# Channel sums of one half of the channels on ScalarE in place of VectorE block statistics

## The diff under test

For the first half of the channels (`o` = 0) ScalarE now sums, over each block of 448 pixels, x - m and (x - m)^2, where m is the channel's mean at the norm before; each is one activation with an accumulated output. The norm before stores -m. VectorE keeps the block statistics of the second half. At the last norm VectorE reduces the 28 block sums of either kind, scales them and forms mean and variance by five small instructions where one aggregation stood. The four constants move to the head of the file.

```diff
+GT = 7
+STEPS = TILES // GT
+GN = GT * P
+HALVES = GN // BN
...
-    def __init__(self, nc, k, ctx, sem, tag, turn, ps):
+    def __init__(self, nc, k, ctx, sem, tag, turn, ps, first=None):
...
-        for t in range(CT):
+        if self.first is not None:
+
+            sums, less = self.first, self.k.less_mean
+            step(nc.vector.tensor_reduce(out=sums[:], in_=self.k.about[:], op=ALU.add, axis=AX.X))
+            step(nc.vector.tensor_scalar(sums[:], sums[:], 1.0 / N, None, ALU.mult))
+            step(nc.vector.tensor_tensor(self.agg[:, 0, 0:1], sums[:, 0:1], less[:], ALU.subtract))
+            step(nc.vector.tensor_tensor(self.agg[:, 0, 1:2], sums[:, 0:1], sums[:, 0:1], ALU.mult))
+            step(nc.vector.tensor_tensor(self.agg[:, 0, 1:2], sums[:, 1:2], self.agg[:, 0, 1:2], ALU.subtract))
+        for t in range(0 if self.first is None else 1, CT):
             step(nc.vector.bn_aggr(self.agg[:, t, :], self.k.bn[:, t, :, :]))
...
         step(nc.vector.tensor_copy(small["ga"][:], self.rstd[:]))
+        if self.first is None:
+            step(nc.vector.tensor_scalar(self.k.less_mean[:], self.agg[:, 0, 0:1], -1.0, None, ALU.mult))
...
+        apart = sb("apart", [P, 2, BN])
+        moments_done = sem("fin_moments")
...
+                def moments(s, p, h):
+
+                    for j in range(HALVES):
+                        act.wait_ge(y_read, s * 4 + j + 1)
+                        if s > 0 or j > 0:
+                            act.wait_ge(moments_done, 2 * (s * HALVES + j))
+                        img = x[:, 0, s * GN + j * BN:s * GN + (j + 1) * BN]
+                        for i, f2 in enumerate((ACT.Identity, ACT.Square)):
+                            nc.scalar.activation(apart[:, i, :], img, f2, bias=k.less_mean[:],
+                                                 accum_out=k.about[:, i, s * HALVES + j:s * HALVES + j + 1]).then_inc(moments_done, 1)
+
-                in_step([(2, deviation), (1, head_deviation), (2, norm), (0, squares)], STEPS)
+                in_step([(2, deviation), (1, head_deviation), (2, norm), (0, squares), (4, moments)], STEPS)
+                act.wait_ge(moments_done, 2 * STEPS * HALVES)
...
                 def block_stats(s, p, h):
                     dve.wait_ge(y_read, (s + 1) * 4)
-                    for o in range(CT):
+                    for o in range(1, CT):
...
-        norm = ChannelNorm(nc, k, ctx, sem, "gn3", 5, o_ps[0][0])
+        norm = ChannelNorm(nc, k, ctx, sem, "gn3", 5, o_ps[0][0], sb("about_sums", [P, 2]))
...
+        k.less_mean = sb("less_mean", [P, 1])
+        k.about = sb("about_mean", [P, 2, STEPS * HALVES])
         k.bn = sb("block_stats", [P, CT, N // BN, 6])
```

More of the change, by code:

```diff
@@ L549 @@
 class ChannelNorm:
-    def __init__(self, nc, k, ctx, sem, tag, turn, ps):
+    def __init__(self, nc, k, ctx, sem, tag, turn, ps, first=None):
         def sb(name, shape):
             return ctx.enter_context(nc.sbuf_tensor(tag + name, shape, F32))
-        self.nc, self.k, self.turn, self.ps = nc, k, turn, ps
+        self.nc, self.k, self.turn, self.ps, self.first = nc, k, turn, ps, first
         self.agg, self.stats = sb("agg", [P, CT, 2]), sb("stats", [P, 2 * CT])
@@ L1337, in _ @@
                 over_tiles(tile)
[L1340 to L1343, removed]
 def finish_tokens(nc, k, a, sem):
```

## The computation

```python
def _gn(v, G=32, eps=1e-05):
    B_, C_, H_, W_ = v.shape
    g = v.reshape(B_, G, C_ // G, H_, W_)
    m = jnp.mean(g, axis=(2, 3, 4), keepdims=True)
    s = jnp.var(g, axis=(2, 3, 4), keepdims=True)
    return ((g - m) / jnp.sqrt(s + eps)).reshape(v.shape)

x = x + _L0_conv_ref(_gn(x), ...)
x = x + _L1_conv_ref(_gn(x), ...)
x = x + _L2_conv_ref(_gn(x), ...)   # tokens: projections, scan over chunks, then in the finish:
                                    #   xq + _ln(Z1_bar) per head; _ln over 256 channels; @ o_w.T
x = x + _L3_conv_ref(_gn(x), L3_conv_kernel)   # 4x4 filter per channel
```

## The kernel as it stood

| | before |
|---|---|
| median of three runs | 3086.82 us |
| lowest, highest | 3080.41, 3088.03 us |
| the profiled execution's own time | 3085.58 us |
| its span | 3083.8 us |
| VectorE busy over the span | 2655.1 us (86%) |
| TensorE, ScalarE, GpSimd busy over the span | 2121.3, 1350.3, 1103.9 us |
| VectorE busy, 2764 to 2917 us of the span (153 us) | 150.20 us |
| ScalarE busy, the same stretch | 77.55 us |
| GpSimd busy, the same stretch | 83.77 us |
| TensorE busy, the same stretch; its granted clock | 119.98 us; 0.82 |

### One profiled run, no edit

One profiled execution on the slowest core, in us unless ns is written; L12 is line 12 of the kernel. 1 busy time (PEld: TensorE's weight loads), 2 busy tenths in 40 slices (PEclk: granted clock), 3 DMA queues, 4 the chain that ended last, 5 costly groups with the idle time before them and its releaser, 6 DMA issues. The chain is left out here.

```text
span 3083.8 us, 125791 instructions
## 1 busy us (share of the span) xinstructions
PE 2121.3 (69%) x49112; PEld 1486.9 (48%) x49112; DVE 2655.1 (86%) x10562; ACT 1350.3 (44%) x4849; POOL 1103.9 (36%) x1329
## 2 busy tenths in 40 slices
PE   1000000277777759999999999999999999947889
PEld 1000000144444436666666666666666666623379
DVE  6999999789999978888888888888888888869966
ACT  5100200055555535555555555555555555435455
POOL 0000000078888853333333333333333333245400
PEclk9555555599999965555555555555555555567889
DMA  4000000123333322222222222222222222143212
GB/s 172 0 0 0 0 0 0 56 107 139 131 139 131 137 94 48 47 48 45 48 48 48 47 45 48 48 48 47 46 47 48 48 49 48 35 143 129 72 73 102
DMA packets 379986, 197.29 MB, mean 64 GB/s; under 512 B 260016, under 2 KB 349368, under 8 KB 378296
## 3 DMA queue, kind: packets, MB, share of 16 engines
q1 hardware_dynamic: 378216, 189.41, 21.6%
q10 hardware_dynamic: 1232, 0.39, 0.1%
HBM read 98.14 MB, written 91.52 MB: 62 GB/s over the span
## 5 line engine op out<-in xcount | busy, mean ns | idle before, releaser
L1046 POOL TENSOR_TENSOR scan_lhs<-scan_raw_sb,scan_pair_mask 128x128 f32<-128x128 f32 x392 | 172.8, 461 | 940.3 <-ACT scan_raw_sb L1085 940.3
L1108 ACT ACTIVATE scan_sc_root<-scan_st 128x1 f32<-128x1 f32 x784 | 159.0, 203 | 693.1 <-DVE scan_st L1308 693.1
L1038 POOL TENSOR_SCALAR scan_kq_blocks<-scan_kq_compact,constants 128x256 f32<-128x256 f32 x392 | 358.7, 929 | 9.3 <-DMA scan_kq_compact<-dram_kq_features 9.2
L1161 PE MATMUL scan_zbar_ps<-scan_grad_sum,constants 32*32 32x128 f32 x1568 | 358.4, 406 | 0.0
L764 PE MATMUL ps_qk<-constants,proj_w_nat 128*128 128x128 f32 x8 | 2.2, 434 | 500.1 <-DMA proj_b_row<-in_ttt_b_dram 500.1
L1182 PE MATMUL scan_z_ps<-scan_grad,scan_lhs_scaled 32*32 32x32 f32 x6264 | 257.6, 246 | 123.0 <-DVE scan_grad L1325 111.4
L1188 PE MATMUL scan_w_ps<-scan_grad,scan_lhs_scaled 32*64 32x32 f32 x6264 | 341.9, 299 | 0.0
L460 DVE SCALAR_TENSOR_TENSOR pool<-pool,limits 128x12768 f32<-128x12768 f32 (+2 forms) x24 | 322.1, 13422 | 2.4 <-POOL pool L398 1.6
L1118 ACT ACTIVATE scan_lhs_scaled<-scan_lhs,scan_sc_rq 128x128 f32<-128x128 f32 x784 | 315.0, 402 | 7.7 <-DVE scan_sc_rq L1313 0.6
L1306 DVE CUSTOM_DVE_ANT_0 scan_sc_y<-scan_z_ps,scan_g_lr 128x32 f32<-128x32 f32 x784 | 150.1, 191 | 149.5 <-PE scan_z_ps L1182 132.2
L1177 PEld LDWEIGHTS scan_zbar_ps<-scan_w_state,scan_kq_blocks 64*32 64x32 f32 x6272 | 154.8, 136 | 237.4 <-issue 224.7
(11 more groups left out here) (294 smaller groups left out, 5740.6 us busy)
## 6 DMA issues: line engine op xcount, KB each, us to landing
dram_scan_rows<-proj_row SPq DMA_DIRECT2D x98, 272.0 KB, 2.1
scan_rows<-dram_scan_rows SPq DMA_DIRECT2D x784, 34.0 KB, 2.1
dram_kq_features<-proj_kqT SPq DMA_DIRECT2D x98, 256.0 KB, 2.1
scan_kq_compact<-dram_kq_features SPq DMA_DIRECT2D x196, 128.0 KB, 2.5
image<-in_x_dram SPq DMA_DIRECT2D x8, 1568.0 KB, 20.1
dram_q_tokens<-proj_qk_rotated SPq DMA_DIRECT2D x98, 128.0 KB, 1.7
dram_scan_outputs<-scan_zbar SPq DMA_DIRECT2D x784, 16.0 KB, 1.6
fin_z<-dram_scan_outputs SPq DMA_DIRECT2D x14, 896.0 KB, 5.0
```

The costliest lines, as they stand in the source:

```text
L1038: nc.gpsimd.tensor_scalar(kqE[:, p, :, :, j // 2, j % 2, :], kqc[:, j // 2, :, p * CH:(p + 1) * CH, :], k.chan_head[:, j % 2:j % 2 + 1], N ...
L1161: last = nc.tensor.matmul(zb_ps[half][rows_of(r), 0:HALF * HD], k.pair_ones[rows_of(r)], gsum[rows_of(r), at:at + HALF, :].rearrange("p n ...
```

## Expected

The prediction took VectorE to bound the token finish, with GpSimd's chain 0.28 us behind. Finish 3.1 us plus tail 1.0 less earlier norm 0.2 made 3.9 us less: 3083 us, range 3076 to 3091 us.

## On the chip

About level: a run takes 0.29% more time than it did.

The changed kernel took 3095.66 us (median of six runs, 3094.24 to 3096.59) against 3086.68 us before (six runs, 3080.41 to 3089.62). The ratio is 1.0029, 95% interval 1.0018 to 1.0039: slower by about 9 us. The profiled execution took 3095.69 us, with a span of 3093.9 us.

A forecast was written before the change was run, and what follows sets the result against it.

The forecast's parts named there:

- The finish is bound by VectorE with GpSimd's chain right behind it: Token finish: statistics save VectorE 1.1 us a step, but GpSimd's chain ends only 0.28 us earlier; eleven steps give 3.1 us.
- Four activations a step: ScalarE in the finish: four activations, 1792 elements together, estimated 2.5 to 3.2 us, fit in 5.26 us idle before the deviation.
- The strongest way to the other side: Finish: activations over 5.26 us a step delay deviation and norm; 1 us in fourteen steps gives about 3098 us; slower 0.10.
- The tail gains 1.0 us: End of the finish: the exposed last statistics fall from 2.21 us to 1.1; tail -1.0 us.
- the five tiny instructions: Last norm: five VectorE instructions of about 0.2 us replace one aggregation of 0.93 us; no gain.
- The earlier norm costs 0.2 us: Norm before the finish: one more tiny VectorE instruction, +0.2 us.
- The forecast gain of 3.9 us: Whole kernel: 3.1 + 1.0 - 0.2 = 3.9 us less, 0.13%, giving 3083 us.

## Review

### Why the prediction was wrong

The forecast was 3083 us, 4 us less than before, with a range to 3091 us; the kernel took 3095.66 us against 3086.68 (ratio 1.0029, 1.0018 to 1.0039), 9 us more.

The main cause: the change puts one small VectorE instruction, the one that stores the negative mean, into the norm ahead of the token projection, and with it the projection's loop takes 10.20 us for two steps in place of 9.97, 10.4 us in all. With that instruction alone the old kernel took 3097.70 us against 3085.07 us (ratio 1.0035, 1.0023 to 1.0046), so it accounts for the whole loss of 9 us. With the instruction's work moved to the start of the finish, the changed kernel took 3084.95 us (ratio 0.9998, 0.9988 to 1.0007).

How it works: in the first turn of the loop's body VectorE's multiply of the keys and GpSimd's one-column power start within 0.05 us of each other. In the kernel before, the power is first and takes 0.55 us. With any more instructions ahead of the loop, one or eight, the multiply starts 0.09 us sooner, gets ahead, and the power takes 0.79 us; VectorE then waits for it. It is the order that counts: in the changed kernel's first pass of the loop the multiply still came 0.02 us behind, and the power took 0.55 us. With the multiply put behind the power's result, the power took 0.55 us in all 98 steps. The Trainium skill, in "SBUF — State Buffer", section "SBUF: two separate sides", says that a VectorE instruction with two SBUF inputs and a GpSimd instruction that reads SBUF contend for a shared port pair, and that whichever "starts first gets the pair for the whole instruction". The traces agree only in part. Where the multiply starts 0.05 us ahead, the power loses 0.24 us, less than the 0.38 us of the multiply (0.43 less 0.05) that it would have to sit out. Where the power starts 0.05 us ahead, the multiply loses nothing: it takes 0.42 us.

The steps of the prediction:

- The finish is bound by VectorE with GpSimd's chain right behind it, so half of the statistics is worth only 0.28 us a step, 3.1 us in eleven: right. A step went from 14.32 to 14.05 us, the rest became a wait of 0.70 us for GpSimd, and from the first to the last features it was 182.6 us after 185.5.
- Four activations a step, 2.5 to 3.2 us, fit into ScalarE's idle time: right. They took 2.92 us, and 2.18 us of idle time were left. The strongest way to the other side, ScalarE too slow, did not happen. (Its price was 1 us too high: 14 us on top of 3083 us are 3097 us, and not 3098.)
- The tail gains 1.0 us: wrong. It gained 0.1. From the end of the last add to the first instruction of the last norm it was 2.26 us after 2.54, 0.3 us less: the last statistics took 1.15 us in place of 2.2, but VectorE, done at 2941.21 us, then waited for ScalarE's last sum, which ended at 2941.81 us. Then the second of the five tiny instructions, put at 0.2 us, took 2.69 us, beside GpSimd's memset of 2.92 us. The old kernel has one such instruction too, the copy behind the aggregations: 1.04 us, and it ended 0.03 us after the memset (2936.74 and 2936.71 us). There 1.86 us of aggregation ran beside the memset unhindered; here only the 0.21 us of a reduction did. From the start of the last norm to its gathered statistics it was 4.67 us after 2.94, 1.7 us more. That the tail came out even is TensorE's doing: its last products began at a granted clock of 0.52 of full speed before (about 1.2 GHz) and of 1.00 after (2.4 GHz), and the first add came 12.96 us after the last features in place of 14.50. It came after 12.96 us as well, at a clock of 1.00, in a kernel whose finish was unchanged and that had only one more instruction ahead of the projection, so this isn't the merit of the sums. Between these two kernels, both at a clock of 1.00, the way from the last features to the last norm's square root is 26.1 us with the old finish and 27.5 us with the new one: the tail that was to gain 1.0 us costs 1.5 us.
- The earlier norm costs 0.2 us: this is the step that failed. As a duration it was right (ScalarE idles 0.82 us before its first activation of the projection, where it idled 0.63 us). But the term stood for all that this instruction does, and it decided the time: 10.4 us more in a loop that the instruction isn't part of. The other terms were all of the finish and its tail; the projection, where VectorE already waited for a one-column power of GpSimd in 52 of 98 steps, had no term in the sum.
- The scan took 2.0 us more. That isn't laid to the change: six kernels with the same scan as before or after took 1562.5 to 1566.3 us for it.

Without this side effect the change is worth nothing that the runs can resolve: 3084.95 us, on a chip on which the old kernel took 3085.07 us, with an interval from 3.7 us less to 2.2 us more. The forecast gain of 3.9 us lies just outside it. The 2.9 us of the finish are there in the traces, and the 1.0 us of the tail is not.

The rival causes are ruled out: the new tiles alone, which move all projection tiles by 256 bytes, gave 3086.49 us (ratio 1.0002, 0.9992 to 1.0011), and the same instruction at a place where VectorE waits 5.8 us anyway, so that nothing starts later, gave 3097.32 us (1.0034, 1.0023 to 1.0046).

What stays open: why the multiply follows the variance after 0.28 us in the old kernel and after 0.19 us with more instructions ahead. The second turn of the same loop has 0.08 us in both. The first turn of the first pass, which no jump back leads into, has 0.56 us in the old kernel, 0.26 us with one instruction more and 0.19 us with eight, so the jump back isn't the whole reason. The Trainium skill, in "Runtime: NRT & Kernel Launch", section "Instruction fetch mechanics", says that a taken branch whose target is outside the two pages of instructions that the engine holds forces a fetch before execution goes on. No run here shows a fetch, and from the second pass on eight more instructions gave the same 0.19 us as one.

### What to carry to other kernels

Where two engines start instructions that slow each other within 0.1 us of each other in a loop of a hundred steps, even one instruction more ahead of the loop can change their order: before a change is judged, look in every stage that shares code or a stream with it, and compare the stages' lengths in the two traces first. Put a helper instruction of a later stage into that stage's own waiting time, not into an earlier stage's set-up. Work taken off the bounding engine is worth the gap to the second chain (0.28 us of 1.1 here), and a chain of tiny VectorE instructions is better not begun while GpSimd clears a large tile: two columns took 2.69 us here.

### What the runs showed of the hardware that was not expected

- One VectorE instruction ahead of a loop changed the issue within the loop's first turn by 0.09 us, from the second pass on, and a 128x1 power on GpSimd took 0.55, 0.68 or 0.79 us by how it overlapped with a 128x256 multiply on VectorE.
- A two-column TENSOR_SCALAR on VectorE ran 2.69 us beside a GpSimd memset and ended with it, while a TENSOR_REDUCE ended after 0.21 us beside it, and in the old kernel two aggregations (0.93 us each, and 0.91 us for one behind the memset in the new kernel) ran beside it nearly without loss.
- The order of two VectorE instructions in the projection is worth 92 us: with the keys' multiply one place later the kernel took 3187.86 us. Each step took 1 us more: the multiply, no longer hidden in a wait, took 0.82 us, and a later rotation on VectorE took 1.48 us in place of 0.41, as it now started 0.34 us behind a 128x512 sum on GpSimd and ended 0.28 us after it.
- A 128x256 VectorE instruction that started during a 128x512 one of GpSimd ended 0.28 us after it in three places (0.82, 0.82 and 1.48 us, in place of 0.41 to 0.43), but the multiply that started 0.05 us behind the 128x1 power took its usual 0.42 us.
